# Four image layers on eight cores: how the row recurrence turns its finished rows, and filler matmuls in its gaps

## The chip, the cores and the metric

The kernel runs on the eight NeuronCores of one Trainium2 chip. Each core takes two of the sixteen images; the cores don't talk to each other. A core has a matrix engine (TensorE, PE in the profile, with its weight loads shown apart as PEld), a vector engine (VectorE, DVE), an activation engine (ScalarE, ACT), a general engine (GpSimd, POOL), a queue engine for transfers (SyncE, SP), a scratch memory of 128 partitions and a matmul memory (PSUM) of 8 banks of 512 f32 per partition. The metric is the device time of the slowest core in microseconds (us), as the median of several runs.

## The reference

Four layers, each `x = x + f(group_norm(x))`, on images of 256 rows, 256 columns and 32 channels:

```python
x = x + _L0_conv_ref(_gn(x), ...)   # cubic splines, per channel
x = x + _L1_conv_ref(_gn(x), ...)   # cosine transform along W, Fourier along H, 32x32 modes mixed, back
x = x + _L2_conv_ref(_gn(x), ...)   # the row recurrence
x = x + _L3_conv_ref(_gn(x), ...)   # Fourier along both, 16x16 modes mixed, back, gelu
```

Layer 2 is a recurrence down the rows. With `r` of the row above, a row is

```python
def step(carry, row):
    x = row + carry
    r = jax.nn.relu(conv_row(x) + b)    # 5 taps along W, 32 -> 32 channels, padding 2 and 2
    return (r, r)
```

so row h can't begin before row h-1 is through. Layer 3 begins with a transform of the result of layer 2 along W (16 frequencies, real and imaginary part: 32 outputs per channel and row).

## The kernel before

Both images of a core stay in the scratch memory as `images` (X in the code). A partition is (q, c): c one of 32 channels, q the column modulo 4. The free axis is (image, row h, j), where j is the column divided by 4, 64 of them. So a row of one image is 64 elements on all 128 partitions, and 8 rows are a chunk of 512 elements.

The stages follow one another as blocks; at the end of each block all engines wait for each other. They are: loading and turning the images, norm(0), the spline layer, forward(1), mix(1), inverse(1), norm(2), scan() (the row recurrence), forward(3), mix(3), inverse(3). norm(2) works out mean and scale by a chain of small operations on VectorE with two matmuls of PE between (`norm_tensor`, L422), and in the gaps of the chain VectorE sets up the buffers of the recurrence (`scan_setup`).

In scan() the order on each engine is written out by hand, with the row number h as the clock. Semaphores say who waits for whom; a wait stops everything behind it on the same engine.

- **VectorE, row h (L1292):** waits for the product of row h-1 (semaphore `conv`), takes the maximum of it and the negative bias, and adds the normalised row h. That is the input of the row's convolution (semaphore `rows`). 128 or 130 columns for both images: even rows are stored without, odd rows with a shift by half the taps. At each row that is a multiple of 8 it also waits for `z_ready`. From row 17 on, behind each odd row, it measures 4 finished rows of one image for the next norm (`measure`, L1274).
- **TensorE, row h (L1426):** waits for `rows`, does two f32 matmuls of 128 or 130 columns (each is two passes in the profile) and releases `conv`. Behind an odd row follows `pads(h + 1)` (L1416), a small bf16 matmul of the 64x128 tile `pad_rows` with the 64x130 tile `pad_cols`, which opens the sum of the next even row. Then comes `aside(h)`: work for layer 3 on rows that are finished. A **turn** (L1380) transposes the four 128x128 blocks of a chunk of one image into PSUM, two behind an even and two behind the next odd row. A **fold** (L1395) multiplies turned tiles with the transform's weights `dw`: 8 matmuls of 256 columns with 64 outputs for a group of 16 rows, one behind every second row.
- **ScalarE:** `rectify` (L1321) applies bias and relu to four rows at once, `normalise` (L1307) makes the input rows of a later chunk, `tile_copy` (L1329) copies a turned tile of 128x512 out of PSUM, `fold_copy` (L1334) the folded sums of two groups.
- **GpSimd (L1360):** three additions per four rows put the result into the images; the third releases `row_added`.
- **SyncE:** loads the constants of layer 3 at the start of the stage.

When the last row is through, what is left of turns, folds and measurements runs behind the loops, and the block ends with the last `fold_copy`. forward(1) of layer 1 folds three groups in four by PE transposes, and every fourth by VectorE block transposes (L664: each 32x32 block is turned in place) with four matmuls of 32 outputs per half (L707, weights `dw_halves`).

## Time and profile before

| | us |
|---|---|
| median of 3 runs | 1223.53 (1223.51 to 1227.62) |
| the profiled execution, as a run | 1221.7 |
| its span, slowest of the eight cores (core 1) | 1219.7 |
| spans of the other cores | 1215.6 to 1218.8 |
| PE busy | 1059.4 (87%) |
| VectorE busy | 899.8 (74%) |
| ScalarE busy | 837.8 (69%) |
| GpSimd busy | 639.2 (52%) |
| mean granted TensorE clock of core 1 | 0.918 of full speed |

The span goes from the first to the last instruction of a core. The granted clock is TensorE's, as a share of 2.4 GHz: 1.00 is that level, 0.50 the level of 1.2 GHz. The busy shares are means over eleven stages, so what a change inside one stage is worth is read there. A matmul's record lasts from its start to its modelled end, with the latency of the array; the next one may start earlier, so the distance between starts says how long an instruction holds PE.

### The profile page before, as it was taken

To read this page: it belongs to the slowest core of one execution; us is meant where nothing else is said; L and a number is where in the kernel's file an instruction comes from. 1 tells how busy PE (TensorE), PEld (TensorE's weight loads), DVE (VectorE), ACT (ScalarE), POOL (GpSimd) and SP (SyncE) were. 2 spreads that over 40 slices of the span, in tenths; PEclk is the share of its full clock that TensorE was granted. 3 is DMA by queue.
4 is the path that set the end of the run, shared out by engine and by line. 5 is a ranking of instruction groups with operands and counts; after the bars stand their busy time and mean duration, and the time that the engine had idled before them with its cause. 6 is when DMAs were issued, how large, how long until landed. Compare 5 with 4: busy or idle time off the path is not lost. (4 is left out here: it accounts for less than half of the span.)

```text
span 1219.7 us, 23726 instructions; the slowest of 8 cores (1215.6 to 1219.7 us)
## 1 busy us (share of the span) xinstructions
PE 1059.4 (87%) x9620; PEld 573.0 (47%) x9620; DVE 899.8 (74%) x1454; ACT 837.8 (69%) x974; POOL 639.2 (52%) x512
## 2 busy tenths in 40 slices
PE   5739999999999989835997489999999998599997
PEld 4512222222222227635765366656666665566665
DVE  5849999999999989745989434444444444899997
ACT  4639999999999986514998245555555553465565
POOL 4006877878878760004886134444444443578773
PEclk9969999999999999955999569999999998598899
DMA  8999999999998820260000000000000001022233
GB/s 246 293 272 229 245 229 223 246 226 223 244 228 193 184 60 2 93 186 8 3 2 1 16 1 1 1 1 1 1 1 2 1 1 70 3 78 105 105 121 147
DMA packets 66460, 130.77 MB, mean 107 GB/s; under 512 B 9984, under 2 KB 10624, under 8 KB 64048
## 3 DMA queue, kind: packets, MB, share of 16 engines
q1 hardware_dynamic: 65520, 128.67, 40.1%
q8 instruction: 76, 1.25, 0.4%
q0 software_dynamic: 832, 0.59, 0.2%
q14 instruction: 32, 0.26, 0.1%
HBM read 95.68 MB, written 33.55 MB: 106 GB/s over the span
## 5 line engine op out<-in xcount | busy, mean ns | idle before, releaser
L567 PE MATMUL ps<-arena,w_taps 128*32 128x512 f32 x3072 | 362.4, 602 | 19.0 <-ACT arena L553 15.2
L553 ACT ACTIVATE arena<-arena,spline_knots 128x2048 f32<-128x2048 f32 x192 | 363.9, 1988 | 14.6 <-DVE arena L499 14.6
L499 DVE TENSOR_SCALAR arena<-arena,spline_knots 128x2048 f32<-128x2048 f32 x192 | 285.3, 1500 | 15.4 <-DMA arena<-turned_x 12.9
L1360 POOL TENSOR_TENSOR images<-images,arena 64x256 f32<-64x256 f32 (+1 forms) x192 | 133.4, 695 | 217.0 <-ACT arena L1321 206.9
L1292 DVE SCALAR_TENSOR_TENSOR arena<-ps,small,arena 128x128 f32<-128x128 f32 (+1 forms) x256 | 90.0, 352 | 198.3 <-PE ps L1426 197.7
L567 PEld LDWEIGHTS ps<-arena,w_taps 128*32 128x32 f32 x3072 | 85.5, 109 | 295.1 <-issue 171.3
L1426 PE MATMUL ps<-arena,w_taps 128*128 128x130 f32 (+1 forms) x1024 | 192.9, 314 | 27.9 <-DVE arena L1292 27.9
L542 POOL TENSOR_TENSOR arena<-arena,images 128x512 f32<-128x512 f32 x64 | 146.6, 2290 | 93.6 <-DVE arena L508 93.5
L998 POOL COPY arena<-images 64x512 f32<-64x512 f32 x128 | 162.4, 1299 | 51.6 <-PE ps L1098 50.7
L1426 PEld LDWEIGHTS ps<-arena,w_taps 128*128 128x128 f32 x1024 | 142.0, 200 | 94.3 <-DVE arena L1292 92.5
L534 POOL TENSOR_SCALAR arena<-images,spline_knots 128x512 f32<-128x512 f32 x64 | 136.4, 2132 | 65.4 <-POOLq L431 65.4
L1098 PE MATMUL ps<-arena 128*64 128x256 f32 x1024 | 139.6, 414 | 7.3 <-DVE arena L998 4.6
L1321 ACT ACTIVATE arena<-ps,small 128x520 f32<-128x520 f32 x64 | 44.6, 697 | 114.0 <-DVE arena L1292 111.5
L1307 ACT ACTIVATE arena<-images,row_shift,row_scale 128x256 f32<-128x256 f32 x189 | 108.9, 594 | 4.2 <-PEq L431 2.9
L1109 ACT ACTIVATE arena<-ps 128x512 f32<-128x512 f32 (+1 forms) x108 | 89.0, 825 | 14.2 <-PE ps L1073 7.1
L1098 PEld LDWEIGHTS ps<-arena 128*64 128x64 f32 x1024 | 72.2, 145 | 48.5 <-issue 10.9
L1128 ACT ACTIVATE arena<-ps,small 128x512 f32<-128x512 f32 x64 | 44.6, 698 | 54.5 <-PE ps L1098 53.8
L1073 PE MATMUL ps<-w_inverse,spectrum_stage 32*64 32x64 f32 x1024 | 65.8, 295 | 15.9 <-DVE spectrum_stage L958 6.2
L1395 PE MATMUL ps<-arena,w_forward 128*64 128x256 f32 x256 | 78.8, 403 | 0.1
L1147 DVE TENSOR_TENSOR images<-images,arena 128x512 f32<-128x512 f32 x64 | 71.2, 1114 | 7.0 <-ACT arena L1128 7.0
L998 DVE COPY arena<-images 64x512 f32<-64x512 f32 x64 | 74.2, 1164 | 0.0
L1073 PEld LDWEIGHTS ps<-w_inverse,spectrum_stage 32*64 32x64 f32 x1024 | 62.1, 213 | 22.3 <-issue 9.0
(152 smaller groups left out, 1205.6 us busy)
## 6 DMA issues: line engine op xcount, KB each, us to landing
arena<-turned_x SPq DMA_DIRECT2D x256, 256.0 KB, 5.6
arena<-in_x SPq DMA_DIRECT2D x64, 256.0 KB, 5.9
turned_x<-images SPq DMA_DIRECT2D x16, 1024.0 KB, 9.1
out<-arena SPq DMA_DIRECT2D x64, 256.0 KB, 2.0
arena<-in_r_pack SPq DMA_DIRECT2D x8, 1024.0 KB, 8.1
arena<-in_k_pack SPq DMA_DIRECT2D x2, 1024.0 KB, 7.3
w_taps<-in_w SPq DMA_DIRECT2D x40, 4.0 KB, 1.6
w_forward<-in_c_dw POOLq DMA_DIRECT2D x1, 128.0 KB, 4.1
```

The lines of the kernel that those rows point to most:

```text
L499: eng.tensor_scalar(SQ[n % 4], U4[i % 3], ktab[:, at + d:at + d + 1], ktab[:, at + 3 + d:at + 4 + d], ALU.max, ALU.min).then_inc(clamped, 1)
L534: eng.tensor_scalar(YC[i % 2], X[:, chunk(i)], ktab[:, at + 7:at + 8], ktab[:, at + 6:at + 7], ALU.min, ALU.max).then_inc(held, 1)
L542: eng.tensor_tensor(YS[i % 2], YS[i % 2], X[:, chunk(i)], ALU.add).then_inc(carried, 1)
L553: eng.activation(SQ[n % 4], SQ[n % 4], ACT.Square, bias=ktab[:, at + 8 + d:at + 9 + d]).then_inc(squared, 1)
L567: last = eng.matmul(PS[q * C:(q + 1) * C, i % 4 * 2 + part, :], diag[:, at:at + C], SQ[n % 4][:, q * SC:(q + 1) * SC], start=(d == 0), sto ...
L998: copy(MOVING[n % len(MOVING)][k][OF_X[k]], columns(n)[OF_X[k]].rearrange("p h j -> p j h")).then_inc(staged[k], 1)
L1073: last = eng.matmul(PS[OF_WAVE[k], wave_bank(w), ci * HALF:(ci + 1) * HALF], spectrum[rows, e * HALF:(e + 1) * HALF, i], along, start=True ...
L1098: last = eng.matmul(bank(n)[OF_X[k], :, jj], MIXER[k][:, n % CPI * 2 + jj, :], MOVING[n % len(MOVING)][k][:, jj, :], start=True, stop=True)
L1292: eng.scalar_tensor_tensor(v, product((h - 1) % H), bias_neg2[:, :], z, ALU.max, ALU.add)\
L1307: ins = eng.activation(dst, src, ACT.Identity, bias=row_shift[half, e:e + 1], scale=row_scale[half, e:e + 1])
L1360: return eng.tensor_tensor(x, x, r[half, parity, :, :, shift:shift + J], ALU.add)
L1426: last = eng.matmul(product(h), w, v, start=(shift == 1 and d == 0), stop=(d == 1))
```

## The change

Turning the finished rows for layer 3 goes from PE and ScalarE to VectorE: behind each even row from row 16 on, `turn(n)` transposes the 32x32 blocks of 4 rows of one image (128x256) from the images straight into the tile `BLOCK3`, which lies where `TURN` lay. The folds take the form that forward(1) has for its VectorE groups: per group of 16 rows two halves of four matmuls with 32 outputs and 256 columns, `dw_halves` as weights, behind the rows 16g + 32 and 16g + 36. The turns on PE and the tile copies on ScalarE are gone. The constants are dealt out anew: `dw_halves` exists for both layers and is loaded for layer 3, `dw` for layer 1 alone.

New are filler matmuls, whose result nobody reads. `busy(times)` multiplies the bf16 tile `pad_rows` with `pad_cols`, read three times over (390 columns), into bank 5. Five stand ahead of row 0, two behind every row that has no half fold. In norm(2), PE does eight f32 matmuls of 128 columns behind its two means.

```diff
@@ norm, tensor
                     for n in range(2):
                         norm_tensor(eng, layer, sums, n)
+                    if layer == 2:
+                        for _ in range(8):
+                            eng.matmul(PS[:, 6, 0:P], ident[:, :], group[:, :], start=True, stop=True)
@@ scan, vector
+                    def turn(n):
+
+                        c, e, half = n // 4, n // 2 % 2, n % 2
+                        g = c // 2
+                        eng.wait_ge(row_added, c * 2 + half + 1)
+                        if g >= 2 and n % 8 == 0:
+                            eng.wait_ge(folded, g - 1)
+                        at = (e * 2 + c % 2) * CH + half * 256
+                        src = X[:, e * HW + c * CH + half * 256:e * HW + c * CH + (half + 1) * 256]
+                        eng.transpose(BLOCK3[g % 2][:, at:at + 256], src).then_inc(blocks, 1)
                         if h >= 2 * RR and h % 2:
                             measure(done)
                             done += 1
+                        elif h >= 2 * RR:
+                            turn((h - 2 * RR) // 2)
                     for n in range(done, NCK * 4):
+                        turn(n)
                         measure(n)
@@ scan, tensor
+                        rhs = BLOCK3[g % 2].rearrange("p (e n r s c) -> p e r s n c", e=2, n=8, r=2, s=2)
+                        for e in range(2):
+                            for par in range(2):
+                                at = (e * 2 + par) * C
+                                last = eng.matmul(PS[at:at + C, 6 + g // 2 % 2, g % 2 * 256:(g % 2 + 1) * 256],
+                                                  dw_halves[:, half * 32:(half + 1) * 32], rhs[:, e, par, half],
+                                                  start=(half == 0), stop=(half == 1))
+                    def busy(times):
+
+                        for _ in range(times):
+                            eng.matmul(PS[:, 5, 0:6 * JS].rearrange("p (r b j) -> p r b j", r=3, b=B), pad_rows[:, :],
+                                       pad_cols[:, :].rearrange("p (b j) -> p b j", b=B).unsqueeze(1)
+                                       .broadcast_to([64, 3, B, JS]), start=True, stop=True)
+
                     pads(0)
+                    busy(5)
                     for h in range(H):
...
-                        aside(h)
+                        if not aside(h):
+                            busy(2)
```

TensorE in the recurrence before, an even row with a turn and a fold behind it, and an odd row with pads and the rest of the turn (`w2_taps` are the convolution's weights, `ident` the identity, `w_forward` is `dw`):

```order
L1426 MATMUL ps<-arena,w2_taps 128x130 [waits rows]
L1426 MATMUL ps<-arena,w2_taps 128x130
L1380 MATMUL ps<-ident,images 128x128 [waits scan_tile_out,row_added]
L1380 MATMUL ps<-ident,images 128x128
L1395 MATMUL ps<-arena,w_forward 64x256
L1426 MATMUL ps<-arena,w2_taps 128x2x64 [waits rows]
L1426 MATMUL ps<-arena,w2_taps 128x2x64
L1416 MATMUL ps<-pad_cols,pad_rows 128x130
L1380 MATMUL ps<-ident,images 128x128 x2
```

And with the change, an even row with a half fold, an odd row with pads and fillers, and the matmuls of the next even row (`w_forward_halves` is `dw_halves`, L1410 the fillers):

```order
L1422 MATMUL ps<-arena,w2_taps 128x130 [waits rows]
L1422 MATMUL ps<-arena,w2_taps 128x130
L1385 MATMUL ps<-arena,w_forward_halves 32x256 [waits scan_blocks]
L1385 MATMUL ps<-arena,w_forward_halves 32x256 x3
L1422 MATMUL ps<-arena,w2_taps 128x2x64 [waits rows]
L1422 MATMUL ps<-arena,w2_taps 128x2x64
L1404 MATMUL ps<-pad_cols,pad_rows 128x130
L1410 MATMUL ps<-pad_cols,pad_rows 128x390 x2
L1422 MATMUL ps<-arena,w2_taps 128x130 [waits rows]
L1422 MATMUL ps<-arena,w2_taps 128x130
```

Behind a row's two matmuls, a turn or a fold or both stood before; now two fillers stand there, or four short matmuls twice in 16 rows.

VectorE in the recurrence before:

```order
L1292 SCALAR_TENSOR_TENSOR arena<-ps,small,arena 128x2x64 [waits conv]
L1292 SCALAR_TENSOR_TENSOR arena<-ps,small,arena 128x130 [waits conv]
L1274 BN_STATS arena<-images 128x6 [waits row_added]
L1292 SCALAR_TENSOR_TENSOR arena<-ps,small,arena 128x2x64 [waits conv]
L1292 SCALAR_TENSOR_TENSOR arena<-ps,small,arena 128x130 [waits conv]
```

and with the change:

```order
L1303 SCALAR_TENSOR_TENSOR arena<-ps,small,arena 128x2x64 [waits conv,z_ready]
L1286 STREAM_TRANSPOSE arena<-images 128x256 [waits scan_folded,row_added]
L1303 SCALAR_TENSOR_TENSOR arena<-ps,small,arena 128x130 [waits conv]
L1275 BN_STATS arena<-images 128x6 [waits row_added]
L1303 SCALAR_TENSOR_TENSOR arena<-ps,small,arena 128x2x64 [waits conv]
```

The transpose stands between the even row and the odd one, with the same wait for `row_added` as the measurement and, once in 16 rows, one for the fold that read the tile.

## Rows read from the trace of the kernel before

**Rows 1.** Timeline, norm(2) and first row: start us, us, engine line operation, idle before

```profile
678.65 0.58 PE L422 MATMUL ps<-small,group 128*128 128x2 f32 x2 [1.66 <-DVE small L378]
...
681.47 0.71 DVE L1227 COPY arena<-small 64x8 f32<-64x8 f32 x4
...
682.72 0.27 PE L1416 MATMUL ps<-pad_cols,pad_rows 64*128 64x130 bf16 x1 [3.48 <-PEq L431]
...
684.53 0.35 DVE L1292 SCALAR_TENSOR_TENSOR arena<-ps,small,arena 128x128 f32<-128x128 f32 x1 [0.65 <-ACT arena L1307]
```

**Rows 2.** Timeline, the last row and the end of the recurrence's stage

```profile
1011.51 0.35 DVE L1292 SCALAR_TENSOR_TENSOR arena<-ps,small,arena 128x130 f32<-128x130 f32 x1 [0.81 <-PE ps L1426]
...
1015.78 1.08 DVE L1274 BATCH_NORM_STATS2 arena<-images 128x6 f32<-128x256 f32 x3 [1.95 <-POOL images L1360]
...
1021.02 0.60 ACT L1334 ACTIVATE arena<-ps 128x512 f32<-128x512 f32 x1 [2.05 <-PE ps L1395]
```

**Rows 3.** Stretches: us, busy of PE, PEld, DVE, ACT, POOL, granted clock, DMA

```profile
684.00:712.00 28.00, 21.56 (x73) 15.87 (x74) 5.97 (x17) 9.23 (x17) 6.23 (x9) 0.50 0.06 15
712.00:716.00 4.00, 3.98 (x16) 3.23 (x17) 1.04 (x3) 1.88 (x4) 2.08 (x3) 0.50 0.00 0
716.00:720.00 4.00, 3.38 (x21) 2.42 (x19) 1.77 (x6) 2.78 (x6) 1.13 (x2) 0.95 0.00 0
800.00:1000.00 200.00, 187.31 (x1042) 121.00 (x1042) 82.93 (x240) 115.50 (x207) 83.40 (x121) 1.00 0.00 1
```

**Rows 4.** Timeline of VectorE, a row early in the recurrence

```profile
706.34 0.35 DVE L1292 SCALAR_TENSOR_TENSOR arena<-ps,small,arena 128x130 f32<-128x130 f32 x1 [1.33 <-PE ps L1426]
```

**Rows 5.** Timeline of VectorE, two rows with no side work between

```profile
718.79 0.35 DVE L1292 SCALAR_TENSOR_TENSOR arena<-ps,small,arena 128x130 f32<-128x130 f32 x1 [0.81 <-PE ps L1426]
...
719.95 0.35 DVE L1292 SCALAR_TENSOR_TENSOR arena<-ps,small,arena 128x128 f32<-128x128 f32 x1 [0.47 <-PE ps L1426]
```

**Rows 6.** Timeline of VectorE, eight rows later on (128x128: even rows, 128x130: odd)

```profile
800.35 0.35 DVE L1292 SCALAR_TENSOR_TENSOR arena<-ps,small,arena 128x128 f32<-128x128 f32 x1 [0.53 <-PE ps L1426]
801.51 0.35 DVE L1292 SCALAR_TENSOR_TENSOR arena<-ps,small,arena 128x130 f32<-128x130 f32 x1 [0.81 <-PE ps L1426]
801.78 0.42 DVE L1274 BATCH_NORM_STATS2 arena<-images 128x6 f32<-128x256 f32 x1
802.80 0.35 DVE L1292 SCALAR_TENSOR_TENSOR arena<-ps,small,arena 128x128 f32<-128x128 f32 x1 [0.60 <-PE ps L1426]
803.95 0.35 DVE L1292 SCALAR_TENSOR_TENSOR arena<-ps,small,arena 128x130 f32<-128x130 f32 x1 [0.81 <-PE ps L1426]
...
805.39 0.35 DVE L1292 SCALAR_TENSOR_TENSOR arena<-ps,small,arena 128x128 f32<-128x128 f32 x1 [0.75 <-PE ps L1426]
...
809.13 0.35 DVE L1292 SCALAR_TENSOR_TENSOR arena<-ps,small,arena 128x130 f32<-128x130 f32 x1 [0.81 <-PE ps L1426]
...
810.35 0.35 DVE L1292 SCALAR_TENSOR_TENSOR arena<-ps,small,arena 128x128 f32<-128x128 f32 x1 [0.53 <-PE ps L1426]
```

**Rows 7.** Timeline of PE in layer 1, a fold by halves

```profile
483.70 1.07 PE L707 MATMUL ps<-arena,w_forward_halves 128*32 128x256 f32 x16
```

**Rows 8.** Timeline of PE, an odd row (four passes) and what follows

```profile
804.64 0.71 PE L1426 MATMUL ps<-arena,w_taps 128*128 128x128 f32 x4
805.28 0.23 PE L1416 MATMUL ps<-pad_cols,pad_rows 64*128 64x130 bf16 x1
805.44 0.44 PE L1380 MATMUL ps<-ident,images 128*128 128x128 f32 x2
```

**Rows 9.** Durations in ns (minimum/median/maximum) of lines L1426, L707 and L664

```profile
L1426 PEld LDWEIGHTS ps<-arena,w_taps x1024: 186/191/338, 684.9 to 1012.3; 128*128 128x128 f32 x171
L1426 PE MATMUL ps<-arena,w_taps x1024: 275/275/586, 684.9 to 1012.4; 128*128 128x128 f32 x86, 128*128 128x130 f32 x85
...
L707 PE MATMUL ps<-arena,w_forward_halves x64: 379/379/403, 471.4 to 507.2; 128*32 128x256 f32 x64
...
L664 DVE STREAM_TRANSPOSE arena<-images x16: 689/690/694, 459.1 to 498.2; 128x512 f32<-128x512 f32 x16
```

More of the change, by code:

```diff
@@ L1200, in build_program @@
         NT4 = 4 * NG
+        BLOCK3 = [ARENA[:, k * 2048:(k + 1) * 2048] for k in range(2)]
         def scan_setup(eng):
@@ L1339, in _ @@
                         normalise(1, part)
-                    for h in range(QUAD, fold_at(NG - 1) + 18):
+                    for h in range(QUAD, fold_at(NG - 1, 1) + 3):
                         if h % QUAD == 0 and h // QUAD <= NQ:
@@ L1370, in _, with fold @@
                 def _(eng):
-                    def turn(t, part):
-                        e, c = t % 2, t // 2
-                        if part == 0:
-                            eng.wait_ge(row_added, c * 2 + 2)
-                            if t >= 2:
-                                eng.wait_ge(tile_out, t - 1)
-                        x = X[:, e * HW + c * CH:e * HW + (c + 1) * CH]
-                        for n in range(part * 2, part * 2 + 2):
-                            last = eng.transpose(PS[:, 4 + t % 2, n * P:(n + 1) * P], x[:, n * P:(n + 1) * P], ident[:, :])
-                        if part:
-                            last.then_inc(turned, 1)
-                    folds = [(q, e) for q in range(Q) for e in range(2)]
-                    def fold(g, i):
-                        q, e = folds[i]
-                        if i == 0:
-                            eng.wait_ge(tile_out, 4 * g + 4)
+                    def fold(g, half):
+                        if half == 0:
+                            eng.wait_ge(blocks, 8 * g + 8)
                             if g == 0:
@@ L1393, in fold @@
                                 eng.wait_ge(fold_out, g // 2 - 1)
-                        rhs = TURN[g % 2].rearrange("p (e n f) -> p e n f", e=2, f=P)
-                        ins = eng.matmul(PS[e * 64:(e + 1) * 64, 6 + g // 2 % 2, g % 2 * 256:(g % 2 + 1) * 256],
-                                         dw[:, q * 64:(q + 1) * 64], rhs[:, e, :, q * C:(q + 1) * C],
-                                         start=(q == 0), stop=(q == Q - 1))
-                        if i == len(folds) - 1:
-                            ins.then_inc(folded, 1)
+                        rhs = BLOCK3[g % 2].rearrange("p (e n r s c) -> p e r s n c", e=2, n=8, r=2, s=2)
[5 more added lines that the diff above has]
+                                                  start=(half == 0), stop=(half == 1))
+                        if half:
+                            last.then_inc(folded, 1)
                     def aside(h):
-                        for t in range(NT4):
-                            for part in range(2):
-                                if h == turn_at(t) + part:
-                                    turn(t, part)
                         for g in range(NG):
-                            for k in range(8):
-                                if h == fold_at(g) + 2 * k:
-                                    fold(g, k)
+                            for half in range(2):
+                                if h == fold_at(g, half):
+                                    fold(g, half)
+                                    return True
+                        return False
                     def pads(h):
@@ L1429, in _ @@
                             pads(h + 1)
-                        aside(h)
-                    for h in range(H, fold_at(NG - 1) + 16):
+                        if not aside(h):
+                            busy(2)
+                    for h in range(H, fold_at(NG - 1, 1) + 1):
                         aside(h)
@@ L1462, in by_tile, with by_half @@
         return t.reshape(128, Q * 64)
-    halves = dct.reshape(32, 2, J // 2, Q).transpose(3, 2, 1, 0).reshape(128, 64)
+    def by_half(m):
+        return m.reshape(32, 2, J // 2, Q).transpose(3, 2, 1, 0).reshape(128, 64)
     ang = 2 * np.pi * k32[:, None] * h / H
@@ L1476, in shape_constants @@
     f = lambda a: np.ascontiguousarray(a, dtype=np.float32)
-    return {"c_ident": f(np.eye(128)), "c_group": f(group), "c_dw": f(np.stack([by_tile(dct), by_tile(dft)])),
-            "c_dw_halves": f(halves),
+    return {"c_ident": f(np.eye(128)), "c_group": f(group), "c_dw": f(by_tile(dct)),
+            "c_dw_halves": f(np.stack([by_half(dct), by_half(dft)])),
             "c_fh1": f(fh1), "c_fh3": f(fh3), "c_dk": f(np.stack([dct, dk3])),
```

27 lines of the change are left out of this document (7 added, 20 removed).

## The prediction

> **What bounds the kernel now.** I read the stages first, then inside the one that the change touches. The profiled execution spans 1219.7 us on its slowest core (1221.7 us as a run; the median of the runs is 1223.5, so my sum is a saving taken off both). The recurrence over the 256 image rows runs from the first row operation of VectorE at 684.53 us to the last at 1011.51 us [rows 1, 2], 327.0 us, a quarter of the span. It is a strict chain: VectorE forms row h (L1292, 0.35 us), TensorE multiplies it (L1426), VectorE may then form row h+1. No engine is full in it; what counts is the length of one turn of this chain, and three things lengthen it.
>
> First, the clock. The granted clock is 0.50, the 1.2 GHz level, from before the first row until about 716 us [rows 3]; a row there begins after 1.33 us idle and an operation of 0.35, so rows are 1.68 apart [rows 4]. Later it is 1.00, the 2.4 GHz level [rows 3], and rows with nothing between them are 1.16 us apart, 718.79 to 719.95 [rows 5]. The rise follows the 4 us in which the transposes on PE begin (row 16) and PE was busy for 3.98; in the 28 us before, rows alone had kept it busy for 21.56 [rows 3].
>
> Second, PE's side work. Eight rows take 800.35 to 810.35 = 10.00 us. The even-to-odd steps are 1.15 to 1.16; the odd-to-even ones are 1.29, 1.44, a second 1.44 that is not shown, and 1.22 [rows 6]. The delay is made after an even row: a fold there costs 0.07, a turn and a fold 0.28. Third, 1.29 and 1.22 have the same fold ahead of them, so 0.07 of the 1.29 is the second wait (z_ready) of a row that is a multiple of 8.
>
> **The change part by part.** *Turns and folds leave the row chain.* Per 16 rows, PE loses 16 transposes and 8 whole folds and gets two half folds of 4 matmuls of 32 output columns. A clean group of 8 rows is 8 x 1.155 + 0.07 = 9.31 us, 18.62 per 16, where before has 20.00.
>
> *The half folds.* Layer 1 has this form (L707): 16 records, two halves, take 1.07 us at the full clock, the latency of the last included [rows 7], so a half takes about 0.55 with the switch to the next work. The slot after an even row opens 0.64 us after PE began the row (804.64 to 805.28 [rows 8] shows the same length on an odd row) and closes at 1.155, so it has 0.51. Each half is late by 0.04; 0.08 per 16 rows.
>
> *The fillers.* In the other rows two bf16 matmuls of 390 columns follow. No row shows one. The fp32 passes last 275 ns with 130 columns and 379 with 256 [rows 9]: 0.83 ns per column and 0.17 us of latency that does not hold the array. The bf16 pads pass of 130 columns lasts 0.23 [rows 8], 0.06 over the same latency, so half of that per column, and 390 columns hold the array for 0.16 us, two for 0.325. What lies between instructions decides. Bound from below: nothing, as within a row, where four weight loads of 186 to 191 ns [rows 9] and four passes fit into 0.64 us. Bound from above: the whole step that pads shows when other work follows, 0.16 us for 130 columns (805.28 to 805.44 [rows 8]), which gives 0.16 + 260 x 0.415 ns = 0.27 per filler. I take the lower side, since pads and fillers have one type and one stationary tile, and put a single switch-over of 0.1 (0.16 less the 0.06 of streaming) at the end. After an even row: 0.325 + 0.1 + 0.03 = 0.46, inside 0.51. After an odd row pads go first: 0.06 + 0.46 = 0.52. I book 0.03 us for each odd row, 0.24 per 16 rows, bounds 0 and 0.19 (0.16 + 0.54 - 0.51).
>
> A rule weighs against this. In the Trainium skill, TensorE: Matmul & The Clock Gate, Part 3 (packing small matmuls), a weight load overlaps a running matmul only when their row groups differ; fillers share theirs, so by it I would be at the upper bound. This trace disagrees: loads with all 128 rows are hidden inside a row [rows 8, 9].
>
> *VectorE gets 128 transposes* of 128x256. The 128x512 ones took 690 ns [rows 9]; the measurement of 256 columns takes 0.42 [rows 6], and I take that for the transpose too, from 0.35 (half) to 0.69 (no gain from the smaller size). One stands behind the even row's operation, begins 0.27 us after it as the measurement does in the odd row [rows 6], ends at 0.69 and is covered by PE's part, which holds VectorE until 1.16. Its wait on row_added is one that the next odd row's measurement already passes today without delay. If GpSimd, which adds into the same images, held the transpose up by more than 0.45 us, the row would be late; the measurements beside the same additions show no such thing [rows 6], and I book 0, up to 3 us. The 64 tile copies, as wide as the copy of 0.60 us at the end [rows 2], leave ScalarE, which waits for rows all along: nothing.
>
> *Rows, warm:* 18.62 + 0.08 + 0.24 = 18.94 per 16, 1.184 per row, 301.9 us for 255 steps against 327.0: saved 25.1. Split: about 19 cold steps at 1.675 instead of 1.184 give 9.4, the other 236 at 1.25 instead of 1.184 give the rest.
>
> *The start.* Eight fp32 matmuls go behind the second mean's matmul in the norm stage, which starts at 678.65 and takes 0.58. Sixteen passes at 0.23 to 0.29 (a cold row has four in 1.15) end at about 683.0 to 683.8; VectorE, last today, ends at 682.18 [rows 1]. The stage end moves by 0.8 to 1.6 us: book 1.0. Then pads and five fillers run, some 2 us cold, before row 0 is ready 1.8 us into the stage (682.72 to 684.53 [rows 1]), so they hide. PE has then worked nearly without a gap for over 6 us, and I expect the full clock around row 0. A row that is still cold costs 1.15 + 0.1 + 0.75 = 2.0: one or two of those, book 1.0 over warm.
>
> *The tail.* Today the stage ends after the last copy at 1021.02 + 0.60 [rows 2], bound by PE's transposes and folds after the last addition (1015.78). Now five VectorE operations of some 0.35 (1.08 for three [rows 2]) follow that addition, to 1017.6, then two half folds (1.0 warm, 1.9 cold) and a copy: 1019.5 to 1020.4 where 1021.62 stood. But PE then idles about 4 us, so its clock may fall, and transposes and small sums of the next norm would take 1 to 1.5 us more. Net gain 0.5, from -1 to 2.
>
> Sum: 25.1 - 1.0 - 1.0 + 0.5 = 23.6 us. The profiled run of 1221.7 becomes 1198.1, the median 1223.5 becomes **1199.9**.
>
> **The rivals.** *A, the forecast:* 1192 to 1206, with the odd-row delay 0 to 0.08.
> *B, fillers stick out:* each takes up to 0.27 us. The odd slot is then late by 0.19 and the even one by 0.03; 128 x (0.22 - 0.03) = 24 us and the gain is gone, about 1222; half of it gives 1211. For it: the 0.1 us seen at each switch. Against: none is seen between passes of one shape. The page named above leads here.
> *C, the clock rises late:* if the fillers in the norm and before row 0 don't raise it and it takes the 20 rows that it took today, those cost 2.0 instead of 1.184: 16 us less, 1215. For it: rows alone kept PE busy 77% and stayed cold [rows 3]. Against: with fillers hardly any gap is left.
> *D, slower:* bf16 fillers on 64 of the 128 rows don't hold the clock at all once the transposes are gone, which are what it rose with [rows 3]. A cold row of 2.0 against 1.28 today loses 0.72; with warm rows at 1.184 the balance tips when more than 25 / 0.82 = 30 of the 256 are cold; all of them cold cost some 185 us, 1410. Against: the ordinary matmuls' work per row rises by far more than what is taken.
>
> **How the numbers follow.** A 60%, B 16%, C 7%, D 8%, and 9% for a better fit than I allow (below 1192: 3%) or small losses elsewhere (6%, spread over 1206 to 1222). The range 1191 to 1217 holds A, C and over half of B. A measurement of this kernel tells about 0.5% from no change, 6 us, so faster means below 1217.4: A, C, most of B and half of the rest, 0.83; within: 0.08; slower: D and 1%, 0.09.
>
> **What would show it.** Right: rows 1.16 to 1.20 us apart, odd-to-even steps near 1.19, granted clock 1.00 from the first rows on, first to last row near 303 us, row operations begun about 1 us later. Fillers too long: PE begins even rows over 0.45 us after VectorE began them. Clock: any stretch of the rows at 0.50 with steps near 2.0. Transposes in the way: row operations that wait on nothing of PE.

## The result: slower, and where the time went

The changed kernel takes 1235.21 us (median; 1232.35 to 1264.04) against 1224.85 us (1222.27 to 1227.62) for the kernel before, measured in turn with it. The ratio is 1.0085, with a 95% interval of 1.007 to 1.010: slower by 0.9%. In the run of 1264.04 us the cores of one die ran at a lower granted clock (0.838 to 0.853), and the ratio leaves it out. The prediction was 1199.9 us with a range of 1191 to 1217, and faster at 83%. It is wrong in its sign and outside its range.

Two views show it on core 1, the slowest of the profiled execution (1232.7 us as a run). The first is the page: its span, and the busy time of each engine.

```profile
span 1230.9 us, 24170 instructions; the slowest of 8 cores (1215.3 to 1230.9 us)
...
PE 1101.7 (90%) x9841; PEld 565.6 (46%) x9841; DVE 941.8 (77%) x1582; ACT 802.7 (65%) x910; POOL 639.1 (52%) x512
...
L1422 PE MATMUL ps<-arena,w_taps 128*128 128x130 f32 (+1 forms) x1024 | 201.9, 325 | 2.1 <-DVE arena L1303 0.3
...
```

The row's matmuls (L1422, L1426 before) average 325 ns, and 314 ns on the page of the kernel before, where [rows 9] has a median of 275: in both kernels a part of the rows ran at the lower clock, and in the changed one a larger part. The second view answers to [rows 3]: stretches of the recurrence (us, busy time with counts of PE, PEld, DVE, ACT, POOL, then the granted clock, the DMA share and GB/s).

```profile
684.00:704.00 20.00, 17.69 (x63) 11.56 (x64) 6.89 (x34) 5.97 (x11) 2.07 (x3) 0.50 0.07 19
704.00:764.00 60.00, 60.00 (x205) 33.59 (x204) 17.88 (x52) 15.97 (x29) 14.58 (x21) 0.50 0.00 1
764.00:768.00 4.00, 4.00 (x21) 2.23 (x19) 1.24 (x5) 2.18 (x4) 2.08 (x3) 0.57 0.00 0
768.00:772.00 4.00, 3.95 (x23) 2.33 (x23) 2.46 (x8) 1.55 (x3) 0.70 (x2) 1.00 0.00 0
800.00:1000.00 200.00, 198.64 (x1237) 113.62 (x1237) 118.29 (x342) 99.17 (x175) 89.08 (x129) 1.00 0.00 1
```

From 704 to 764 us PE has no gap at all, 60.00 of 60.00 us busy, and the granted clock is 0.50, the 1.2 GHz level, all that time. In the kernel before it rose at about 716 us with PE busy for 3.98 of 4 us [rows 3]. The rows of that stretch on VectorE (start, duration, what it waited for) answer to [rows 4]:

```profile
702.16 0.35 DVE L1303 SCALAR_TENSOR_TENSOR arena<-ps,small,arena 128x130 f32<-128x130 f32 x1 [1.68 <-PE ps L1422]
704.07 0.35 DVE L1303 SCALAR_TENSOR_TENSOR arena<-ps,small,arena 128x128 f32<-128x128 f32 x1 [1.56 <-PE ps L1422]
706.11 0.35 DVE L1303 SCALAR_TENSOR_TENSOR arena<-ps,small,arena 128x130 f32<-128x130 f32 x1 [1.68 <-PE ps L1422]
```

Steps of 1.91 and 2.04 us; on average 2.02, where a cold row took 1.68 before. On PE the same stretch, and then the point at which the clock rises:

```profile
702.05 0.83 PE L1410 MATMUL ps<-pad_cols,pad_rows 64*128 64x390 bf16 x2
702.81 1.22 PE L1422 MATMUL ps<-arena,w_taps 128*128 128x128 f32 x4
703.97 0.28 PE L1404 MATMUL ps<-pad_cols,pad_rows 64*128 64x130 bf16 x1
...
764.29 1.24 PE L1422 MATMUL ps<-arena,w_taps 128*128 128x130 f32 x4
765.45 1.08 PE L1385 MATMUL ps<-arena,w_forward_halves 128*32 128x256 f32 x8
766.46 1.18 PE L1422 MATMUL ps<-arena,w_taps 128*128 128x128 f32 x4
767.57 0.23 PE L1404 MATMUL ps<-pad_cols,pad_rows 64*128 64x130 bf16 x1
767.64 0.49 PE L1410 MATMUL ps<-pad_cols,pad_rows 64*128 64x390 bf16 x2
```

The two fillers of a slot take 0.83 us cold and 0.49 warm. Between the two levels stands a half fold (L1385), the second of the stage (row 36); 2 us after its start the clock is full, and it stays so. First to last row take 329.5 us (692.6 to 1022.1), where [rows 1, 2] had 327.0. Some 37 rows at 2.02 us instead of 1.17 cost 31 us, more than the 25.1 us that the rows were to save.

Core 1 had 0.50 from its norm to that half fold. Most cores did not. On core 2 the clock rose at 683.75 us, 1.85 us ahead of row 0, and fell again at 687.17, in row 1. Its stretches, and its PE at that point:

```profile
684.00:687.00 3.00, 1.85 (x12) 0.91 (x9) 1.56 (x5) 2.95 (x6) 0.00 (x0) 1.00 0.36 89
688.00:752.00 64.00, 64.00 (x218) 35.92 (x218) 17.60 (x51) 17.50 (x31) 16.68 (x24) 0.50 0.01 2
```

```profile
683.86 0.98 PE L1410 MATMUL ps<-pad_cols,pad_rows 64*128 64x390 bf16 x5
...
685.99 0.71 PE L1422 MATMUL ps<-arena,w_taps 128*128 128x130 f32 x4 [1.15 <-DVE arena L1303]
```

The rise comes before the first bf16 filler (683.86), behind the f32 fillers of the norm. At the full clock the five bf16 fillers take 0.98 us, PE then waits 1.15 us for row 0, and the clock is lost. With the three further traced executions of this kernel, 26 of 32 cores show this: 3.4 us at 1.00, beginning 1.7 to 2.7 us ahead of row 0 and ending 0.7 to 1.8 us after its start. The six others stay at 0.50, as core 1 does. In the kernel before and in the first experiment, which have no norm fillers, none of the 16 cores rises there.

The other 218 rows of core 1 are what was forecast. A warm pair answers to [rows 6, 8], on PE:

```profile
903.63 0.23 PE L1404 MATMUL ps<-pad_cols,pad_rows 64*128 64x130 bf16 x1
903.70 0.49 PE L1410 MATMUL ps<-pad_cols,pad_rows 64*128 64x390 bf16 x2
904.15 0.71 PE L1422 MATMUL ps<-arena,w_taps 128*128 128x130 f32 x4
904.79 0.50 PE L1410 MATMUL ps<-pad_cols,pad_rows 64*128 64x390 bf16 x2
```

and on VectorE:

```profile
903.74 0.35 DVE L1303 SCALAR_TENSOR_TENSOR arena<-ps,small,arena 128x128 f32<-128x128 f32 x1 [0.47 <-PE ps L1422]
904.01 0.44 DVE L1286 STREAM_TRANSPOSE arena<-images 128x256 f32<-128x256 f32 x1
904.90 0.35 DVE L1303 SCALAR_TENSOR_TENSOR arena<-ps,small,arena 128x130 f32<-128x130 f32 x1 [0.45 <-PE ps L1422]
```

The next row's matmul begins at 904.15, 0.41 us after VectorE began the row, as it does where nothing stands ahead of it (800.35 to 800.76 in the kernel before): fillers and pads, through in 0.52 us, delay nothing. The transpose begins 0.27 us after the row operation and takes 0.44.

Of the rise of 11.2 us in the span, 8.1 us stand before the first row (692.6 against 684.5), 2.5 in the rows and 0.6 behind them. The 8.1 us are not explained by the change: on cores 0 and 1 the inverse transform of layer 1, which is unchanged, ran in this one execution at a lower clock (0.73 and 0.76 from 580 to 640 us, where the other cores had 0.92 to 0.96 and core 1 had 1.00 before), and those two cores began the rows at 692.6 and 695.6 us, while the six others began at 681.7 to 686.6. In three further executions of the same kernel all cores began them at 680 to 688. So the figure to explain in this execution is why the rows take 325 to 330 us and not 302. It makes a tie, not a loss of 10.4 us: a further execution in which all eight cores had such rows took 1220.9 us. What makes most runs slower than that is taken up in the experiments, at the repetition of the changed kernel.

### The profile page after: what moved, and what is told of

It reads as the page before. It is cut to its first block and busy times, and to the rows that moved or that the text cites. A ratio compares the mean times of both kernels' runs of the same rounds, so it can differ in the third digit from the quotient of the medians.

```text
span 1230.9 us, 24170 instructions; the slowest of 8 cores (1215.3 to 1230.9 us)
## 1 busy us (share of the span) xinstructions
PE 1101.7 (90%) x9841; PEld 565.6 (46%) x9841; DVE 941.8 (77%) x1582; ACT 802.7 (65%) x910; POOL 639.1 (52%) x512
## 5 line engine op out<-in xcount | busy, mean ns | idle before, releaser
L570 PE MATMUL ps<-arena,w_taps 128*32 128x512 f32 x3072 | 361.0, 600 | 19.4 <-ACT arena L556 15.7
L1422 PE MATMUL ps<-arena,w_taps 128*128 128x130 f32 (+1 forms) x1024 | 201.9, 325 | 2.1 <-DVE arena L1303 0.3
L1422 PEld LDWEIGHTS ps<-arena,w_taps 128*128 128x128 f32 x1024 | 148.9, 209 | 108.9 <-DVE arena L1303 108.9
L1101 PE MATMUL ps<-arena 128*64 128x256 f32 x1024 | 150.3, 438 | 4.4 <-DVE arena L1001 4.0
L1410 PE MATMUL ps<-pad_cols,pad_rows 64*128 64x390 bf16 x461 | 126.7, 358 | 0.0
L1321 ACT ACTIVATE arena<-images,row_shift,row_scale 128x256 f32<-128x256 f32 x189 | 105.7, 592 | 4.2 <-PEq L431 3.4
L1101 PEld LDWEIGHTS ps<-arena 128*64 128x64 f32 x1024 | 74.7, 154 | 52.6 <-issue 12.7
L1150 DVE TENSOR_TENSOR images<-images,arena 128x512 f32<-128x512 f32 x64 | 68.4, 1071 | 11.1 <-ACT arena L1131 11.1
```

Of the source, the lines that this page charges most:

```text
L570: last = eng.matmul(PS[q * C:(q + 1) * C, i % 4 * 2 + part, :], diag[:, at:at + C], SQ[n % 4][:, q * SC:(q + 1) * SC], start=(d == 0), sto ...
L1101: last = eng.matmul(bank(n)[OF_X[k], :, jj], MIXER[k][:, n % CPI * 2 + jj, :], MOVING[n % len(MOVING)][k][:, jj, :], start=True, stop=True)
L1321: ins = eng.activation(dst, src, ACT.Identity, bias=row_shift[half, e:e + 1], scale=row_scale[half, e:e + 1])
L1410: eng.matmul(PS[:, 5, 0:6 * JS].rearrange("p (r b j) -> p r b j", r=3, b=B), pad_rows[:, :], pad_cols[:, :].rearrange("p (b j) -> p b j", ...
L1422: last = eng.matmul(product(h), w, v, start=(shift == 1 and d == 0), stop=(d == 1))
```

## The experiments

**Theory 1** is the one of the prediction with its place corrected: fillers do their work, but something lets the clock rise late. **Theory 2**: fillers whose stationary tile fills 64 of the 128 array rows don't raise the clock, whatever PE's busy share, and something with all 128 rows must. Each expectation numbers its own theories anew. They were written from the cores that were cold from the norm on, and so don't mention the short rise ahead of row 0.

**No fillers**: the turns and folds of the change alone.

```diff
-                    if layer == 2:
-                        for _ in range(8):
-                            eng.matmul(PS[:, 6, 0:P], ident[:, :], group[:, :], start=True, stop=True)
...
-                    busy(5)
...
-                        if not aside(h):
-                            busy(2)
+                        aside(h)
```

> The changed kernel without any filler matmul: the turns by VectorE and the short folds alone. Nobody reads what the fillers write, so the computation is whole. In the changed kernel the clock stayed at 1.2 GHz over rows 0 to 37 and rose 2 us after a half fold. Theory 1 (the fillers as they are neither raise the clock nor hold it; the f32 half folds raise it, and rows then hold it): cold rows are 1.68 us apart instead of 2.02, rise near row 36 as with fillers, warm rows 1.165: first to last row 36 x 1.68 + 219 x 1.165 = 316 us, about 12 less than the 327 to 329 with fillers; about 1220. Theory 2 (the fillers hold the clock once it is up): without them the clock falls back after each pair of half folds, most rows are 1.68 us apart, first to last row about 400 us, kernel about 1300. Rival 3 (the first folds raised it by chance): the clock never rises, 427 us in the rows, about 1325. On the other question, why two of the eight cores came into the rows 8 to 12 us later in the changed kernel: if fillers on other cores cause it, the spans of the eight cores lie within 6 us here; if not, they spread by 15 again.

Measured: 1311.31 us (1293.16 to 1313.63), ratio 1.0605 (1.0498 to 1.0712); rows first to last 386 to 404 us on the eight cores. Stretches of core 5 (columns as above):

```profile
684.00:828.00 144.00, 118.88 (x441) 83.47 (x440) 53.14 (x153) 47.31 (x83) 43.68 (x63) 0.50 0.00 1
828.00:852.00 24.00, 17.41 (x109) 11.81 (x108) 14.14 (x41) 11.16 (x20) 9.58 (x14) 0.99 0.00 1
852.00:868.00 16.00, 13.00 (x49) 9.11 (x50) 6.73 (x20) 4.73 (x9) 4.99 (x8) 0.51 0.00 0
```

Rows and half folds alone leave the clock low for over 110 us, and when it does rise it falls again: here after 24 us, on the eight cores after 6 to 99 us. So the fillers are needed, and in the changed kernel they hold the clock once the rows run warm: 1.00 over the 200 us after 800. What the half-height ones don't do is raise it, or keep it around row 0.

**Fillers on all 128 rows**: the same bf16 matmuls, as many columns, with a stationary tile of 128 rows; the 64 added rows hold zeros in both operands.

```diff
-        pad_rows = ctx.enter_context(nc.sbuf_tensor("pad_rows", [64, P], mybir.dt.bfloat16))
-        pad_cols = ctx.enter_context(nc.sbuf_tensor("pad_cols", [64, 2 * (J + 1)], mybir.dt.bfloat16))
+        pad_rows = ctx.enter_context(nc.sbuf_tensor("pad_rows", [P, P], mybir.dt.bfloat16))
+        pad_cols = ctx.enter_context(nc.sbuf_tensor("pad_cols", [P, 2 * (J + 1)], mybir.dt.bfloat16))
...
-                                       .broadcast_to([64, 3, B, JS]), start=True, stop=True)
+                                       .broadcast_to([P, 3, B, JS]), start=True, stop=True)
```

> The changed kernel with fillers that use all 128 rows of the array (the added 64 rows of the tiles hold zeros); columns, type and places are the same, and the sums of the pads stay on 64 rows. If the fillers failed to raise the clock because they use half the array's rows, it now rises within the first few rows: the 38 cold rows at 2.02 us become warm at 1.18, first to last row 303 us instead of 327, kernel about 1205 to 1210. If it is the type (bf16) or something else of the fillers, the clock again rises only after the folds at rows 32 to 36 and the time stays at 1232 to 1237.

Measured: 1197.04 us (1192.97 to 1197.76), ratio 0.9743 (0.970 to 0.9786); rows 298.7 to 298.9 us on all eight cores. Stretches of core 2: the fillers and the wait ahead of row 0 (683.2), and most of the recurrence.

```profile
681.00:684.00 3.00, 1.64 (x10) 0.92 (x10) 1.50 (x4) 2.61 (x5) 0.00 (x0) 0.98 0.31 83
700.00:980.00 280.00, 269.37 (x1722) 164.07 (x1721) 165.15 (x476) 137.21 (x241) 123.88 (x179) 1.00 0.00 1
```

On all eight cores the clock is full within 0.5 us of row 0, and it stays. On core 2 of the changed kernel it was lost after a stretch with PE busy for 1.85 of 3 us; here it outlasts the same stretch at 1.64 of 3. In the rows PE is busy for 269.37 of 280 us (96%), less than the 60.00 of 60.00 which left the clock low. Both times the height of the filler's tile decides, and the busy share doesn't. In the Trainium skill, TensorE: Matmul & The Clock Gate, Part 1 (what's actually happening), the clock gate is set by how busy PE has recently been. By that rule the stretch from 704 to 764 us would have been warm; it was cold, so the measurement decides against reading "busy" there as the profile's busy share. This is the point at which the prediction fell: on most cores it had the full clock at row 0 that it expected, and the fillers did not keep it.

**Fillers in f32 with 128 rows**, on the identity, 128 columns:

```diff
-                            eng.matmul(PS[:, 5, 0:6 * JS].rearrange("p (r b j) -> p r b j", r=3, b=B), pad_rows[:, :],
-                                       pad_cols[:, :].rearrange("p (b j) -> p b j", b=B).unsqueeze(1)
-                                       .broadcast_to([64, 3, B, JS]), start=True, stop=True)
+                            eng.matmul(PS[:, 5, 0:P], ident[:, :], group[:, :], start=True, stop=True)
```

> The changed kernel with each bf16 filler of 390 columns replaced by one f32 matmul of 128 columns (two passes) on all 128 rows, identity times the group matrix. If f32 work on the full array is what raises the clock, it rises in the first rows. A filler holds the array for 0.21 to 0.29 us when warm (two passes of 0.11 to 0.15) instead of 0.16: two take 0.43 to 0.58, in the slot of 0.51 after an even row nearly hidden, after an odd row with the pads up to 0.2 too long. Rows 1.18 to 1.27 us apart, first to last row 301 to 325 us. If the clock doesn't rise early either, about 40 rows at 2.1 us and 1240.

Measured: 1205.23 us (1203.33 to 1206.8), ratio 0.9816 (0.9774 to 0.9858); rows 308.4 us on every core, clock 0.98 to 1.00 from 684 us on. They raise the clock too, but are too long for the gap: 1.21 us per row instead of 1.17.

**The kernel before with warming alone**: it keeps its transposes and whole folds, and gets the norm's fillers, five before the rows and two per row up to row 15, all of the last experiment's form.

```diff
                     pads(0)
+                    busy(5)
...
                         aside(h)
+                        if h < 2 * RR:
+                            busy(2)
```

> The kernel before, with its turns on PE and ScalarE, plus f32 fillers of 128 columns only where nothing kept the clock: eight in norm(2), five ahead of row 0, two behind each of the rows 0 to 15. If these raise the clock, the 19 cold steps of 1.675 us become 1.16 to 1.25: 8 to 10 us less in the rows, 1 us lost at the stage's start, about 1216. If they don't, the cold rows get longer (2.0 instead of 1.675) and it is 5 us slower, about 1230.

Measured: 1215.91 us (1214.35 to 1218.19), ratio 0.9905 (0.9863 to 0.9948); rows 316.7 to 317.8 us, clock 1.00. So the full clock from the first row is worth some 10 us to the kernel before (327.0 to 316.8 in the rows; the prediction had 9.4 for it). The step from 316.8 to 298.8, 18.0 us, is the rest, turning and folding off the row chain (the prediction had 15.7 for it).

**Full tiles to row 39, 64 rows after that** (against the kernel of the second experiment):

```diff
-                            busy(2)
+                            busy(2, P if h < 40 else 64)
```

> Fillers on 128 rows of the array ahead of row 0 and up to row 39, and on 64 rows from row 40 on as in the changed kernel. If fillers on 64 rows hold a clock that is up but don't raise it: rows as with 128-row fillers throughout, first to last 299 us, 1197. If they don't hold it: stretches at 1.2 GHz with rows 2.02 us apart, 16 rows of that cost 13 us each.

Measured: 1196.27 us (1192.69 to 1197.94), ratio 0.9761 (0.9735 to 0.9786); rows 298.7 to 299.9 us. Core 1:

```profile
740.00:980.00 240.00, 238.29 (x1488) 136.01 (x1486) 142.14 (x410) 119.92 (x211) 106.73 (x154) 1.00 0.00 1
```

The half-height fillers, which left the clock at 0.50 for 60 us, hold it at 1.00 for 240 us once the rows run warm. Around row 0 they did not hold it. PE waits there, and it does not wait here (238.29 of 240 us busy); no run separates this from other differences.

**Full tiles to row 39, then nothing**:

```diff
-                        if not aside(h):
+                        if not aside(h) and h < 40:
                             busy(2)
```

> 128-row fillers ahead of row 0 and behind rows 0 to 39, none afterwards; turns on VectorE, half folds on PE. It tells whether the rows hold a clock that is up without any filler. In the kernel without fillers the clock rose for 16 to 32 us at a time and fell again, so I expect the same here behind row 40: 40 rows at 1.17, the others 1.16 to 1.68, first to last row 350 to 400 us, 1250 to 1290. If rows and half folds hold it: 298 us, 1196.

Measured: 1285.57 us (1279.86 to 1295.15); rows 322.5 to 387.6 us. Core 0:

```profile
700.00:730.00 30.00, 28.60 (x174) 17.54 (x174) 16.00 (x46) 13.97 (x25) 13.53 (x20) 1.00 0.01 1
730.00:1000.00 270.00, 223.13 (x919) 153.20 (x917) 113.96 (x328) 96.06 (x169) 85.41 (x123) 0.57 0.00 1
```

With fillers gone, the full clock of the first 40 rows is lost on all eight cores, at 734 to 760 us, and comes back for stretches of 6 us up to 160 us (core 5, from 849 us to its last row). So rows and half folds alone can hold it for long, but not reliably. With the run before it this settles that raising and holding are two demands, and that fillers are needed for both.

**One full-height filler per slot instead of two**:

```diff
                         if not aside(h):
-                            busy(2)
+                            busy(1)
```

> The version with 128-row fillers, one behind each row instead of two. It tells whether the second is needed. If one raises and holds the clock: 1197 again, perhaps 1 us less where two stand in the way of the odd rows (rows 1.165 instead of 1.171: 1.5 us). If not: cold stretches with rows 1.68 us apart, up to 1250.

Measured: 1196.26 us (1194.22 to 1200.38), ratio 0.9769 (0.9741 to 0.9796); rows 298.7 to 299.0 us. Core 7:

```profile
700.00:980.00 280.00, 250.52 (x1510) 153.06 (x1509) 164.95 (x475) 138.05 (x243) 125.11 (x180) 1.00 0.00 1
```

PE is busy for 89% and warm. One filler of 128 rows does what two of 64 did not: it is not the number of columns streamed, nor gaps.

**The first half folds taken out**: in the changed kernel, those of the first four groups become a short bf16 matmul on 64 rows (layer 3 then lacks the transform of the first 64 rows of the image).

```diff
+                        if g < 4:
+                            last = eng.matmul(PS[:, 6 + g // 2 % 2, g % 2 * 256:(g % 2 + 1) * 256], pad_rows[:, :],
+                                              pad_cols[:, 0:P].unsqueeze(1).broadcast_to([64, 2, P]), start=True, stop=True)
+                            if half:
+                                last.then_inc(folded, 1)
+                            return
```

> The changed kernel with the eight half folds of the first four groups (rows 32 to 84) each replaced by one short bf16 matmul on 64 rows of the array; layer 3 lacks the transform of the first 64 rows. Fillers as in the changed kernel. Theory 1 (a f32 half fold on the full array is what raises the clock): it stays at 1.2 GHz until the half folds behind rows 96 or 100, so some 62 to 64 rows more take 2.02 instead of 1.18 us; first to last row about 327 + 53 = 380 us, run about 1285. Theory 2 (the clock rises after some 75 us of filler work, whatever the folds do): it rises near row 37 again and the rows take 325 to 330 us.

Measured (two executions): 1309.83 and 1313.65 us. In the first, which was traced, the rows took 375.4 to 378.4 us on six cores and 418 us on cores 5 and 7. Core 0, in stretches:

```profile
700.00:868.00 168.00, 167.02 (x554) 95.45 (x552) 58.10 (x167) 50.18 (x89) 44.25 (x64) 0.50 0.00 1
876.00:884.00 8.00, 7.95 (x45) 4.36 (x45) 4.17 (x12) 3.29 (x6) 3.33 (x6) 0.84 0.00 0
884.00:1000.00 116.00, 115.19 (x717) 65.77 (x716) 68.68 (x198) 57.67 (x102) 51.24 (x74) 1.00 0.00 1
```

and its PE at the first true half fold (L1391 is L1385 of the changed kernel):

```profile
868.15 1.08 PE L1391 MATMUL ps<-arena,w_forward_halves 128*32 128x256 f32 x8
```

The cold stretch grows from some 70 to some 195 us, up to the first half folds at their new place (868.15 and 876.29 us), whatever else PE does in it. So it is the half folds, full height and f32, whose coming raises the clock in the changed kernel's rows. Core 0, with 378.4 us, rose at the second, and the cores with 375.4 at the first. On the two other cores even these two did not raise it (core 5 is still at 0.50 at 972 us, behind six half folds, the last of them at 944.13), and the rows took some 40 us more.

**The changed kernel again**, once as a comparison of its own and twice as a single traced execution, to see how the rise is spread over the cores:

> The changed kernel once more, for the spread of its cores: in the profiled run two of eight cores reached the rows 8 to 12 us late, and in every run some core ended at 1228 or more while others ended at 1213 to 1222. Theory 1 (the moment at which the clock rises differs from core to core): the length from first to last row differs between cores by some 13 us or more, steps of 16 rows between the half folds at 2.02 - 1.18 us a row, and explains the late cores. Theory 2 (late before the rows, by the clock in the stages ahead, which are unchanged): row lengths alike within 5 us, starts of the rows spread by 10. The time again 1232 to 1237.

> One more look at the changed kernel, to find a core that is late within the rows. The two looks so far have 37 to 38 cold rows on all cores (325.4 or 329.6 us from first to last row). If the clock on some core rises only at a later pair of half folds, its rows take 13.5 us longer for each 16 rows (339 or 353 us) and its span is about 1230 or 1243, as spans of other runs are. Otherwise the row lengths are 325 to 330 again.

> The same as the look before it: 325 to 330 us from first to last row where the clock rises at the half folds behind rows 32 and 36, 13.5 us more for each 16 rows by which it rises later.

Measured: 1245.24 us as the median of the comparison (1220.9 to 1281.87), ratio 1.0185 (1.0152 to 1.0218), and 1232.11 and 1238.06 us for the single ones (an untraced one ahead of the first took 1299.17). The rows take one of three lengths: 325.4 us, 329.6 us or 342.5 us. In the traced execution of the comparison (1220.9 us) no core had the long one; in the first single one cores 0 and 1 had it, in the second cores 1 and 6, whose spans are 1236.3 and 1235.6 us where the six others have 1214.6 to 1220.2. In that last execution, core 0 and then core 1 on PE and in stretches:

```profile
749.52 1.08 PE L1385 MATMUL ps<-arena,w_forward_halves 128*32 128x256 f32 x8
...
752.20 0.71 PE L1422 MATMUL ps<-arena,w_taps 128*128 128x130 f32 x4
```

```profile
784.00:792.00 8.00, 8.00 (x34) 4.44 (x32) 2.78 (x8) 2.19 (x5) 2.01 (x4) 0.50 0.01 3
792.00:796.00 4.00, 4.00 (x23) 2.03 (x22) 1.64 (x5) 1.64 (x3) 1.63 (x3) 0.68 0.00 0
796.00:1000.00 204.00, 202.59 (x1264) 115.85 (x1263) 120.86 (x349) 101.53 (x179) 89.92 (x130) 1.00 0.00 1
```

Core 0 is warm after the first half fold (its row's four passes span 0.71 us at 752.20). On core 1 half folds begin at 752.09, 760.23, 784.17 and 792.31, and only the last is followed by the rise. So 325.4 us is a rise at the first half fold (row 32), 329.6 at the second (row 36, as on core 1 above), and 342.5 at the fourth (row 52): 16 rows more at 0.85 us each make 13.6 us, and 12.9 were measured.

Against the 298.8 us of the full-height fillers these lengths are 26.6, 30.8 and 43.7 us more, and the 327.0 of the kernel before are 28.2 more. A core with one of the two shorter ones is level with the kernel before. A core with the long one is 15.5 us behind in the rows, and with eight cores and the slowest setting the time, one is enough.

In the runs without a trace only spans and mean clocks are known. In the main comparison, beside the traced run and that of 1264.04 us, two or three of the eight cores have spans of 1228.4 to 1235.8 us at a mean clock of 0.884 to 0.894, and the others stand at 1212.4 to 1225.9 us. That fits cores with the long rows (1228.0 to 1236.3 us at 0.887 to 0.895 in the two traced executions), but doesn't show them: cores 0 and 1 of the first trace have 1229.5 and 1230.9 us at 0.886 with rows of 329.7 and 329.5, by their slow inverse transform. In this repetition single cores reach 1242 to 1247 us while most others stay at 1214 to 1225; no trace has such a core, and why they are so late is open. So the size of the loss is not settled between 0.9% and 1.9%, and only its direction is the same in both comparisons.

The length goes with the moment at which the clock changed ahead of row 0. All 22 cores with 325.3 to 325.5 us rose 1.7 to 2.3 us ahead of it, all four with 342.4 or 342.5 rose 2.4 to 2.7 us ahead, and the six with 329.5 to 329.7 did not rise there. With the first half folds out the lengths are sorted too, but otherwise: 375.4 or 375.5 without that rise, 378.3 or 378.4 with one 2.1 to 2.5 us ahead, 418 with one 1.8 to 2.1 us ahead. No run moves that moment by itself, so this is a pattern and not yet a cause.

**Fillers in the tail**, on the kernel of the second experiment:

```diff
                     for h in range(H, fold_at(NG - 1, 1) + 1):
+                        if h == fold_at(NG - 1, 0):
+                            busy(18)
                         aside(h)
+                    busy(3)
```

> The version with 128-row fillers throughout, plus 18 fillers while PE waits 3.6 us for the last turned blocks and 3 behind the last half fold. Without them the clock was 0.55 when the last two half folds ran (1.83 us) and 0.68 in the 19 us behind. Expected: the half folds take 1.1 us, the transposes and small sums of the next norm keep the full clock for some us: 1.5 to 2.5 us less than 1197, so 1195. Rival: VectorE's chain of the next norm bounds it, and nothing changes.

Measured: 1195.35 us (1191.17 to 1198.37), ratio 0.9755 (0.9725 to 0.9784). PE of core 2 in the tail, the last ten of the 18 fillers and then the last two half folds:

```profile
988.79 1.81 PE L1410 MATMUL ps<-pad_cols,pad_rows 128*128 128x390 bf16 x10
...
991.09 1.07 PE L1385 MATMUL ps<-arena,w_forward_halves 128*32 128x256 f32 x16 [0.48 <-DVE arena L1286]
```

1.07 us where the changed kernel took 1.93 for them, and last row to next norm 8.0 us (985.1 to 993.13) where the second experiment had 8.8 on its core 2. The step is seen in the trace, but 0.8 us is too little to be told apart in the whole time. The four kernels with full-height bf16 fillers at the start, and fillers of some height throughout, stand at 1195.4 to 1197.0 us, all faster than both kernels of the study, and these comparisons don't rank them.

## Why the prediction was wrong, point by point

**The start, the step that failed.** "PE has then worked nearly without a gap for over 6 us, and I expect the full clock around row 0", one or two cold rows, 1.0 us. On 26 of 32 traced cores the clock did rise some 2 us ahead of row 0. But the term also took for granted that it would stay, and it did not: it fell after 3.4 us, in row 0 or 1, and some 32 rows then ran at 0.50 (some 52 on four cores). On the six others, core 1 among them, PE worked without a gap and the clock stayed at 0.50 for 37 rows. The step took a busy PE for a warm one. The rows that I read for it, [rows 3], show the clock rising together with a higher busy share and with something new on PE, the transposes on the full array, and I named the first as the cause. The fillers on 128 rows, with PE busy for less of the time, are one change to the kernel, and bring it to 1197.0 us; the forecast was 1199.9.

**Rival D came nearest.** It said that fillers on 64 rows don't hold the clock once the transposes are gone. Around row 0 they did not, and in the cold rows behind they did not raise it; between warm rows they hold it (1.00 for 240 us), so the rows did not stay cold to the end. Its break-even was 30 cold rows; 37 were cold on core 1, and its rows took 2.5 us longer than before. **Rival C** had the late rise but took its length, 20 rows, from the kernel before, whose transposes come at row 16; with them gone nothing of full height but the rows' own matmuls comes on PE before row 32. **Rival B** did not come: no filler sticks out. Its price was added up 2 us short, as 24 us on 1199.9 are 1224.

**The cold row**, 2.0 us, was measured at 2.02. This price, right, was multiplied by a wrong count.

**The warm row**, 1.184 us: 298.8 / 255 = 1.172 once the clock is full throughout. The terms: pads and two fillers are through in the 0.52 us up to the next row's matmul (903.63 to 904.15), so the odd-row delay is 0 (booked 0.03 of a range from 0 to 0.19). That is 0.015 per row, about the 0.012 that the rows are shorter. In the second experiment the row behind a half fold is late by 0.05 (booked 0.04). So the lower bound on the fillers' step was the right side: ten in a row in the run with a filled tail take 1.81 us, of which the last one's record is 0.33 (325 ns, the median of L1410 in the changed kernel), so they start 0.165 us apart, and I had 0.16 with nothing between them.

**The transpose**: taken at 0.42 us, measured as here, with no wait for GpSimd but one of 0.3 us in the whole stage.

```profile
L1286 DVE STREAM_TRANSPOSE arena<-images x128: 424/435/446, 724.1 to 1027.6; 128x256 f32<-128x256 f32 x128
its engine sat idle before it (us, times) until:
  POOL images L1362: 0.3, 1
```

**The norm's fillers** were to move the stage's end by 1.0 us (0.8 to 1.6). Sixteen passes took 3.76 us, the cold price, and the end came 0.96 us after VectorE's last copy (689.84 to 690.80) where it came 0.52 after it before: 0.44 us.

**The tail**, a net gain of 0.5 us (-1 to 2): last row to the next norm 8.91 us against 10.42, so 1.5 gained; that norm took 10.78 against 10.04, so 0.7 lost to the lower clock that was foreseen. Net 0.8. The last half folds were cold, 1.93 us as priced:

```profile
1028.13 1.93 PE L1385 MATMUL ps<-arena,w_forward_halves 128*32 128x256 f32 x16 [3.46 <-DVE arena L1286]
```

**The chances** gave 8% to "slower". The start was an assumption on the clock for which no row of the trace had a filler of that height, and it was booked as a term of 1.0 us with no bounds, where the rows up to the first half fold (33 at 0.85 us each, 28 us) were the length that the order of the work gives.

## What to carry to other kernels

A matmul that is there to raise the clock should use the full height of the array: in this kernel fillers with a stationary tile of 64 rows kept PE busy 60.00 of 60.00 us at 1.2 GHz, and the same with 64 rows of zeros added had it at 2.4 GHz from the first row, 38 us less in the median. When a change takes full-height work (transposes here) out of a stretch, ask what else of that kind stands ahead of it before booking the full clock, and give that step a bound of its own. Read the clock on every core and not on the slowest alone: core 1 never showed the short rise at row 0 that most cores had. And a rise that comes at a different row on each core is paid for at the latest one.

## What the runs showed of the hardware that I had not expected

- Raising and holding the clock are two things. Half-height bf16 fillers between f32 rows: 0.50 for 60 us if it was low, 1.00 for 240 us if it was full and PE had no gap.
- With half-height fillers and a wait of 1.15 us ahead of row 0, a full clock was lost after 3.4 us on 26 of 32 cores; with fillers of 128 rows, and PE no busier, it was kept on all eight.
- The added rows held zeros, in the tile and in the moving operand, and worked all the same.
- The same half fold raises the clock on one core and not on the next (rows 325.4, 329.6, 342.5 us; 375 to 418 us with the first ones taken out). Which one does goes with the moment of the clock's change ahead of row 0. Why is open: no run moves that moment alone.
- Open too is why two cores ran the unchanged inverse transform at 0.73 and 0.76 in one execution.
